# A complex feed-forward product by three real products in place of four, on one core

## The edit

The complex product is computed from three real products: m = (x_real + x_imag) A, r = x_real (B - A), i = x_imag (A + B); the imaginary half is m + r and the real half is m - i. GpSimd unfolds A, B - A and A + B into 768 x 1024 (6 slices, two row blocks of 512 columns side by side in each). VectorE adds the halves of the normalized rows; TensorE transposes 12 blocks; a tile is 6 slices x 6 = 36 matmuls into three banks, the third of them shared by all tiles. ScalarE copies m out of its bank, GpSimd adds it to both halves of x + bias, and VectorE adds r and subtracts i. The transposes of the next tile stand after the first of the three products. The weight slices of `ffn` and `att_h` are renumbered. The diff, cut to its core:

```diff
+    SUMS = 3
+    SUM_SLICES = SUMS * (H // 128) // 2
+    slices = [K, K, K, SUM_SLICES, K]
+    first_slice = [0, K, 2 * K, 3 * K, 3 * K + SUM_SLICES]
...
+        self.xsum = [Map(nc, GH_AT + u * 8 * 4 * P, "dense_ffn")(f"xsum{u}", [128, 2, 4, P], F32R) for u in range(2)]
...
+        if self.before is not None and self.index == d.UNFOLDED + 1 and k < self.before.count:
+            if k % 2 == 0:
+                act.wait_ge(self.before.used, k // 2 + 1)
+            else:
+                act.wait_ge(self.before.last_used, self.before.last_count - (d.SUMS - 1) + k // 2)
+        elif self.before is not None and k < self.before.count - 1:
             act.wait_ge(self.before.used, k + 1)
-        elif self.before is not None:
-
-            act.wait_ge(self.before.last_used, 2 * T)
+        elif self.before is not None and k == self.before.count - 1:
+            act.wait_ge(self.before.last_used, self.before.last_count)
         act.activation(d.wh[:, k, :], d.raw[:, n % d.SLOTS, :], ACT.Copy).then_inc(self.high, 1)
...
     def turned_free(self, eng):
 
-        eng.wait_ge(self.mean_scaled, 2 * (T - 1))
+        eng.wait_ge(self.mean_scaled, 2 * (T if self.after.result == "residual" else T - 1))
...
+    def bank(self, u, m):
+        return self.d.agg[1][1] if m == 2 else self.d.own[u][m]
...
+    def add_common(self, pool, t, u):
+        d = self.d
+        if self.result == "residual":
+            pool.wait_ge(self.biased_ready, t + 1)
+            pool.wait_ge(self.common_ready, t + 1)
+            both = d.biased[u][:, :].rearrange("p (j n) -> p j n", n=H)
+            pool.tensor_tensor(both, both, d.common[:, :].unsqueeze(1).broadcast_to([P, 2, H]), ALU.add).then_inc(self.common_added, 1)
...
+                self.add_common(pool, 1 + u, 1 - u)
...
-            then(pool.tensor_tensor(minus[:, :], zero[:, :].broadcast_to([128, H]), w_part[1][:, :], ALU.subtract))
+            then(pool.tensor_tensor(less[:, :], w_part[1][:, :], w_part[0][:, :], ALU.subtract))
+            then(pool.tensor_tensor(w_part[1][:, :], w_part[1][:, :], w_part[0][:, :], ALU.add))
...
-            for src, i, j in ((w_part[0], 0, 0), (w_part[0], 1, 1), (w_part[1], 0, 1), (minus, 1, 0)):
-                pool.dma_start(w_out[bass.ds(k * 128 + i * H, 128), j * H:(j + 1) * H], src[:, :]).then_inc(self.unfold_stored, 16)
+            for m, src in enumerate((w_part[0], less, w_part[1])):
+                pool.dma_start(w_out[bass.ds(pair * 128 + m * 2 * 128, 128), half * H:(half + 1) * H], src[:, :]).then_inc(self.unfold_stored, 16)
...
+    def common_of(self, act, t, u):
+        d = self.d
+        if self.result == "residual":
+            act.wait_ge(self.acc_ready, self.parts * t + 1)
+            act.wait_ge(self.common_added, t)
+            act.activation(d.common[:, :], self.bank(u, 0)[0:P, :], ACT.Copy).then_inc(self.common_ready, 1)
...
                 self.store_y(act, pair * 2 + u, u)
+                self.common_of(act, pair * 2 + (u + 1), 1 - u)
                 self.turn_high(act, pair * 2 + (u + 2), u, pair + 1)
                 self.result_high(act, pair * 2 + (u + 1), 1 - u)
         self.store_y(act, T - 2, 0)
+        self.common_of(act, T - 1, 1)
...
-        dve.tensor_scalar(self.xn_of(u)[:, :], d.x[u][:, :], d.moments[u][:, 0:1], d.rstd[u][:, 0:1],
-                          ALU.subtract, ALU.mult).then_inc(self.xn_ready, 1)
+        xn = self.xn_of(u)
+        ins = dve.tensor_scalar(xn[:, 0:D], d.x[u][:, :], d.moments[u][:, 0:1], d.rstd[u][:, 0:1],
+                                ALU.subtract, ALU.mult)
+        if self.result == "residual":
+            ins.then_inc(self.applied, 1)
+            dve.wait_ge(self.applied, t + 1)
+            ins = dve.tensor_tensor(xn[:, D:D + H], xn[:, 0:H], xn[:, H:D], ALU.add)
+        ins.then_inc(self.xn_ready, 1)
...
-                dve.tensor_tensor(d.ffn_y[u][:, cols], d.own[u][j][0:P, :], d.biased[u][:, cols], ALU.add).then_inc(self.y_ready, 1)
+                cols = slice((1 - j) * H, (2 - j) * H)
+                dve.tensor_tensor(d.ffn_y[u][:, cols], d.biased[u][:, cols], self.bank(u, j + 1)[0:P, :],
+                                  (ALU.add, ALU.subtract)[j]).then_inc(self.y_ready, 1)
...
+        for k in range(4 * self.parts):
             ins = pe.transpose(d.turned[k // 4][:, k % 4, :], self.xn_of(u)[:, k * 128:(k + 1) * 128], d.ident)
-            if k == K - 1:
-                ins.then_inc(self.turned_ready, 1)
+        ins.then_inc(self.turned_ready, 1)
...
+        def sum_slice(u, k):
+            m, r = k // 2, (2, 0, 1)[k // 2]
+            out = self.bank(u, m)[0:P, :]
+            for half in range(2):
+                c, cols = k % 2 * 2 + half, slice(half * H, (half + 1) * H)
+                high, low = (self.rows_in(u, part, r)[:, c, :] for part in range(2))
+                pe.matmul(out, high, d.wh[:, k, cols], start=c == 0, stop=False)
+                pe.matmul(out, high, d.wl[:, k, cols], start=False, stop=False)
+                ins = pe.matmul(out, low, d.wh[:, k, cols], start=False, stop=c == 3)
+            if k % 2:
+                ins.then_inc(self.acc_ready, 1)
+            return ins
+        def first_sums():
+            self.before.banks_free(pe, 0)
+            pe.wait_ge(self.xt_low, 1)
+            for k in range(self.w.count):
+                if k == self.w.count - 2:
+                    self.turn(pe, 1, 1, 0)
+                pe.wait_ge(self.w.low, k + 1)
+                sum_slice(0, k)
+        def sums(t, u, m, first):
+            if m < 2 and not first:
+                pe.wait_ge(self.y_ready, 2 * t - 3)
+            if m == 2:
+                pe.wait_ge(self.y_ready, 2 * t)
+            if m == 0:
+                pe.wait_ge(self.xt_low, t + 1)
+            for k in (2 * m, 2 * m + 1):
+                sum_slice(u, k)
+        def all_sums():
+            first_sums()
+            self.before.banks_free(pe, 1)
+            sums(1, 1, 0, True)
+            self.turn(pe, 2, 0, 1)
+            sums(1, 1, 1, True)
+            sums(1, 1, 2, True)
+            with pe.Fori(1, T // 2 - 1) as pair:
+                for u in range(2):
+                    t = pair * 2 + u
+                    sums(t, u, 0, False)
+                    self.turn(pe, t + 1, 1 - u, pair + u)
+                    sums(t, u, 1, False)
+                    sums(t, u, 2, False)
+            sums(T - 2, 0, 0, False)
+            self.turn(pe, T - 1, 1, T // 2 - 1)
+            sums(T - 2, 0, 1, False)
+            sums(T - 2, 0, 2, False)
+            last_sums()
+        def last_sums():
+            pe.wait_ge(self.y_ready, 2 * T - 5)
+            pe.wait_ge(self.xt_low, T)
+            for k in range(self.w.count):
+                if k == self.w.count // 2:
+                    self.after.turn(pe, 0, 0, 0)
+                if k == 4:
+                    pe.wait_ge(self.y_ready, 2 * T - 2)
+                ins = sum_slice(1, k)
+                if k % 2 == 0:
+                    ins.then_inc(self.w.used, 1)
```

More of the change, by code:

```diff
@@ L85, in __init__, with load_slice @@
         self.raw_loaded = [nc.alloc_semaphore(f"const_raw_loaded{i}") for i in range(self.SLOTS)]
-    def load_slice(self, eng, w, n):
+    def load_slice(self, eng, w, n, k):
         slot = n % self.SLOTS
-        rows = w[n % K * 128:(n % K + 1) * 128, :]
+        rows = w[k * 128:(k + 1) * 128, :]
         eng.dma_start(self.raw[:, slot, :], rows).then_inc(self.raw_loaded[slot], 16)
@@ L124, in __init__ @@
         self.agg = [[bank(f"agg{u}{j}") for j in range(2)] for u in range(2)]
-        self.turned = [self.agg[0][r][:, 0:4 * P].rearrange("p (k n) -> p k n", n=P) for r in range(2)]
+        self.turned = [bank[:, 0:4 * P].rearrange("p (k n) -> p k n", n=P) for bank in (*self.agg[0], self.agg[1][0])]
         local = Map(nc, RAW_AT, "dense")
@@ L152, in __init__ @@
         assert local.at <= HANDED_AT, local.at
+        self.xsum = [Map(nc, GH_AT + u * 8 * 4 * P, "dense_ffn")(f"xsum{u}", [128, 2, 4, P], F32R) for u in range(2)]
         local = Map(nc, GL_AT, "dense_ffn")
-        local.at = GL_AT + G_BYTES - 6 * 4 * D
+        local.at = GL_AT + G_BYTES - 7 * 4 * D
         self.ffn_bias = local("bias_row", [P, D])
         self.biased = [local(f"biased{u}", [P, D]) for u in range(2)]
-        self.xn = local("xn", [P, D])
+        self.xn = local("xn", [P, D + H])
+        self.common = local("common", [P, H])
         self.ffn_y = [local(f"y{u}", [P, D]) for u in range(2)]
     def load_slice(self, eng, n):
-        self.const.load_slice(eng, self.weights[n // K], n)
+        index = max(i for i, first in enumerate(self.first_slice) if first <= n)
+        self.const.load_slice(eng, self.weights[index], n, n - self.first_slice[index])
 class WeightSlices:
@@ L171, in __init__ @@
         self.d, self.index, self.before = d, index, before
+        self.first, self.count = d.first_slice[index], d.slices[index]
         self.next_unfolded = index + 1 == d.UNFOLDED
@@ L176, in convert @@
```

(103 more changed lines are left out.)

## The computation

```python
def _L0_ffn_ref(x, G1_R, G2_R, G1_I, G2_I, bias_real, bias_imag):
    W_real = _unfold_tt(G1_R, G2_R)          # einsum('abcd,cefg->abefdg') -> 512 x 512
    W_imag = _unfold_tt(G1_I, G2_I)
    x_real, x_imag = jnp.split(x, 2, axis=-1)
    out_real = x_real @ W_real.T - x_imag @ W_imag.T + bias_real
    out_imag = x_real @ W_imag.T + x_imag @ W_real.T + bias_imag
    return jnp.concatenate([out_real, out_imag], axis=-1)

x = x + _L0_gnn_ref(_layernorm(x), ...)      # two dense graph layers
x = x + _L0_ffn_ref(_layernorm(x), ...)      # the layer that is changed
x = x + _L1_gnn_ref(_layernorm(x), ...)      # attention
x = x + _L1_ffn_ref(_layernorm(x), ...)      # experts
```

## Where the time went without the edit

| what | value |
|---|---|
| time, median of 3 runs | 1577.46 us (1575.94 to 1581.39) |
| the profiled execution | 1579.92 us, its span 1578.3 us |
| TensorE busy over the span | 1486.5 us (94%) |
| stretch 752.0 to 888.6 us (`ffn`): TensorE, VectorE, ScalarE, GpSimd busy | 136.36, 70.97, 25.56, 34.33 of 136.60 us, granted clock 1.00 |
| TensorE's waits from 745 to 915 us | 0.2 us in all, once, for the normalized rows |
| GpSimd, sum of x and bias, 125x1024, x10 | 2391 / 2404 / 2781 ns (min, median, max) |
| ScalarE, high part, 128x500 | 586 ns each |
| ScalarE, scaled copy of a bank, 125x512 | 684 ns each |

### Profiler output for the unedited kernel

One profiled execution on the slowest core, in us unless ns is written; L12 is line 12 of the kernel. 1 busy time (PEld: TensorE's weight loads), 2 busy tenths in 40 slices (PEclk: granted clock), 3 DMA queues, 4 the chain that ended last, 5 costly groups with the idle time before them and its releaser, 6 DMA issues. The chain is left out here.

```text
span 1578.3 us, 24020 instructions
## 1 busy us (share of the span) xinstructions
PE 1486.5 (94%) x7498; PEld 1262.2 (80%) x7499; DVE 649.4 (41%) x1201; ACT 435.1 (28%) x678; POOL 409.8 (26%) x524
## 2 busy tenths in 40 slices
PE   4999999999999999999999999899994999989995
PEld 3677777777888877777788888899994999979995
DVE  8677731000222410001634756565548525452411
ACT  3222231000221310000210311255643446452421
POOL 1000001011147832222422000235322224342322
PEclk9999999999999999999999999989995999999998
DMA  5344475334365365443632410344452849675333
GB/s 178 127 144 155 140 260 166 103 110 136 121 228 199 140 205 163 136 145 121 206 105 82 134 39 27 88 111 125 118 191 66 286 96 267 197 232 145 83 83 72
DMA packets 66381, 226.01 MB, mean 143 GB/s; under 512 B 20853, under 2 KB 21705, under 8 KB 64155
## 3 DMA queue, kind: packets, MB, share of 16 engines
q1 hardware_dynamic: 48084, 159.37, 32.0%
q0 software_dynamic: 9856, 35.66, 9.5%
q10 hardware_dynamic: 8388, 30.29, 6.0%
HBM read 148.36 MB, written 76.93 MB: 143 GB/s over the span
## 5 line engine op out<-in xcount | busy, mean ns | idle before, releaser
L879 PE MATMUL dense_own<-wh,dense_xt 128*125 128x512 f32 x480 | 192.0, 400 | 0.0
L880 PE MATMUL dense_own<-wl,dense_xt 128*125 128x512 f32 x480 | 189.8, 395 | 0.0
L881 PE MATMUL dense_own<-wh,dense_xt 128*125 128x512 f32 x480 | 189.6, 395 | 0.0
L367 DVE TENSOR_TENSOR dense_y<-dense_own,dense_mean 125x512 f32<-125x512 f32 x40 | 25.9, 686 | 322.9 <-PE dense_own L410 319.7
L408 PE MATMUL dense_own<-wh,dense_xt 128*125 128x512 f32 x320 | 127.0, 397 | 4.8 <-DVE wl L199 4.8
L410 PE MATMUL dense_own<-wh,dense_xt 128*125 128x512 f32 x320 | 126.3, 395 | 0.0
L409 PE MATMUL dense_own<-wl,dense_xt 128*125 128x512 f32 x320 | 126.1, 394 | 0.0
L881 PEld LDWEIGHTS dense_own<-wh,dense_xt 128*125 128x125 f32 x480 | 89.0, 185 | 22.9
L332 ACT ACTIVATE dense_mean<-dense_agg,const_dinv 125x512 f32<-125x512 f32 x36 | 22.8, 684 | 303.6 <-PE dense_agg L402 301.8
L879 PEld LDWEIGHTS dense_own<-wh,dense_xt 128*125 128x125 f32 x480 | 88.9, 185 | 21.8
L880 PEld LDWEIGHTS dense_own<-wl,dense_xt 128*125 128x125 f32 x480 | 89.1, 186 | 21.5
(11 more groups left out here) (348 smaller groups left out, 3435.9 us busy)
## 6 DMA issues: line engine op xcount, KB each, us to landing
dense_xt<-xt SPq DMA_DIRECT2D x20, 1000.0 KB, 5.7
expert_up_raw<-in_gate_up_t SPq DMA_DIRECT2D x16, 1056.0 KB, 5.2
xt<-neigh_xt SPq DMA_DIRECT2D x10, 1000.0 KB, 6.0
xt<-dense_xt SPq DMA_DIRECT2D x10, 1000.0 KB, 4.3
dense_x<-x SPq DMA_DIRECT2D x20, 448.0 KB
const_raw<-in_w_self ACTq DMA_DIRECT2D x16, 512.0 KB, 7.8
expert_down_raw<-in_down_t SPq DMA_DIRECT2D x16, 512.0 KB, 5.4
expert_up_raw<-in_gate_up_t SPq DMA_DIRECT2D x8, 704.0 KB
```

The costliest lines, as they stand in the source:

```text
L367: dve.tensor_tensor(d.y[:, j * H:(j + 1) * H], d.own[u][j][0:P, :], d.mean[j][:, :], ALU.add).then_inc(self.y_ready, 1)
L879: pe.matmul(d.own[u][j][0:P, :], d.xt[u][:, 0, k, :], d.wh[:, k, cols], start=k == 0, stop=False)
L880: pe.matmul(d.own[u][j][0:P, :], d.xt[u][:, 0, k, :], d.wl[:, k, cols], start=False, stop=False)
L881: return pe.matmul(d.own[u][j][0:P, :], d.xt[u][:, 1, k, :], d.wh[:, k, cols], start=False, stop=k == K - 1)
```

## Forecast, written ahead of the run

TensorE was taken to bound the feed-forward stage: 27.8 us of products less 5.1 us of transposes saves 22.7 us, less 6.3 us for new waits at the stage's ends leaves 16.4 us saved: 1561 us, range 1554 to 1569.

## On the chip

New time over old: 0.9892, so faster.

The changed kernel takes 1560.64 us (median; 1558.62 to 1562.36) against 1576.84 us for the kernel before: ratio 0.9892, 95% interval 0.9877 to 0.9907, so 14.7 to 19.4 us less. The profiled execution took 1560.35 us, its span 1558.7 us.

The account below looks back on a forecast made before the run.

Parts of the forecast that it names:

- The main cause: Feed-forward stage, TensorE's queue: 120 products fewer save 27.8 us, 40 transposes more cost 5.1 us, 22.7 us saved over ten tiles.
- The round through the other engines: Feed-forward tiles: longest round through VectorE, GpSimd and ScalarE estimated at 9 to 9.7 us, so TensorE narrowly sets the pitch.
- The wait at the second tile: Start of feed-forward stage: normalization beside a GpSimd add, and the sum, come late by about 1.5 us.
- The strongest way to a slower kernel: Feed-forward stage: GpSimd's adds slow VectorE in every tile, round about 13 us, time 1583 us; chance of slower 0.02.
- The wait at the third tile: Start of feed-forward stage: the third tile's normalization and sum also come late by about 1.5 us.
- The wait ahead of attention: End of feed-forward stage: weight conversion queued behind ScalarE's copy, last tile 2.3 us shorter; attention's rows some 3 us late.

## Afterwards

### Why the prediction was right

The prediction was 1561 us (1554 to 1569), 16.4 us less than before; 1560.64 us were measured, 16.2 us less.

- **The main cause: 12 fewer of 48 matmuls per tile on an engine that has no idle time.** The prediction took 22.7 us from issue spacing, 27.8 us of matmuls less 5.1 us of transposes. Tiles fell from 12.04 to 9.71 us, 23.4 us over ten tiles; most of the 0.7 us more is that four further transposes cost 0.42 us a tile (1.44 - 1.02), not the 0.51 assumed. (The prediction put the tile at 12.2 us before; it was 12.04, and only the difference counts in its sum.) With a fourth matmul put into each product, and all else as changed, tiles took 12.41 us and the kernel 1581.92 us, 0.2% above the kernel before: the gain goes with the matmul count, not with the smaller weights or the new scheme. The reading that mattered was the starts: a matmul's length in the profile is 0.40 us, and 120 times that would have promised 48 us.
- **The round through the other engines stays just under TensorE's pace.** This is the way from a tile's transposes through ScalarE, VectorE and GpSimd to the next normalized rows. It was put at 9 to 9.7 us; results of successive tiles came 9.54 us apart while the stage was late and later 9.21 to 9.26 us, against 9.71 us of TensorE's work. The normalized rows of the fourth tile were ready 0.2 us before their transposes, those of the last two tiles 1.4 and 1.8 us. One round took 10.20 us (ScalarE's two stores ahead of it 1.78 us, at the other tiles 0.8 to 1.1), and there TensorE stood 0.1 us. By these numbers a further cut of TensorE's work in this stage would soon meet that round.
- **The wait at the second tile** was put at 1.5 us and was 1.89 us (1.65 more than before), for the reason named: normalization at 2.90 us and sum at 2.73 us beside GpSimd's adds, 0.81 and 0.69 us with those adds held back, and no wait there. The strongest way to a slower kernel, such slowing in every tile, did not come: from the third tile on the same two operations take 0.81 and 0.69 us, since GpSimd starts on its adds only after VectorE's results, and the row split and the statistics that do run beside the adds keep their 1.26 and 1.28 us.
- **The wait at the third tile**, also put at 1.5 us, was 0.34 us: over-sized, though TensorE's slow work ahead of it hid part. With only ScalarE's last copy queued later, the second tile waited 2.11 us, the clock stayed full behind it, and the third tile waited 0.80 us.
- **The wait ahead of attention** was put at some 3 us and was 3.09 us. The reason named, weight conversion queued behind ScalarE's copy, is not the whole: GpSimd's add for the last tile also held up VectorE's first two weight splits, 3.79 us in place of 2.38 before. With the copy, and so the add, moved behind the first conversions the splits took 2.36 us and the wait was 0.89 us, but 1.39 us came back one tile later. Between two runs that both kept the full clock, one with the copy early and one with it late, attention's first to third transposes came only 0.5 us closer, 25.71 us apart in place of 26.24.
- **The step that was missing: the clock after a wait.** Behind the two waits TensorE ran at half its clock, 1.2 of 2.4 GHz, and in the profiled run that cost 1.7 and 1.2 us. Against it stand two terms that were set too pessimistically, 0.7 us of pace and 0.9 us of waits (6.3 assumed, 5.4 found): 22.7 - 6.3 = 16.4 us was foretold for the stage, and 15.05 us were found there. That the time agrees to 0.4 us is luck; that it lies in the range is not.

What stays open: how much of the wait ahead of attention is ScalarE's order and how much GpSimd's add, which moved together. The clock's share is known for the profiled run alone, and the median of all runs is 16.2 us lower, with an interval of 14.7 to 19.4 us, too wide to hold these terms against one by one.

### What to carry to other kernels

Cost a removed matmul by the distance between starts, not by its length, and subtract what the trade adds to the same queue: here a quarter of the products gave 2.3 us of a 12 us tile. When the bottleneck stage gets shorter, look at both its ends, where the next stage's weights and rows were prepared in its shadow, and at the first tile or two, where the adds of a helper engine meet VectorE's critical operations; hold back adds that nobody waits for yet. At every new wait of TensorE allow for a lower clock behind it, and credit a mended wait only with what it gains between runs of equal clock.

### What the runs showed of the hardware

- **VectorE and GpSimd hold each other up by whole operations, but not in all of them.** Here are GpSimd's rows of the changed kernel, and one of VectorE's:

```profile
761.38 2.40 POOL L620 TENSOR_TENSOR dense_ffn_biased<-dense_x,dense_ffn_bias_row 125x1024 f32<-125x1024 f32 x1
763.75 2.81 POOL L629 TENSOR_TENSOR dense_ffn_biased<-dense_ffn_biased,dense_ffn_common 125x1024 f32<-125x1024 f32 x1
...
779.85 2.42 POOL L629 TENSOR_TENSOR dense_ffn_biased<-dense_ffn_biased,dense_ffn_common 125x1024 f32<-125x1024 f32 x1
...
779.95 1.26 DVE L848 TENSOR_TENSOR dense_xt<-dense_agg,dense_xt 128x500 fp32r<-128x500 f32 x2 [2.59 <-ACT dense_xt L739]
```

  The normalization (2.90 us) that starts at 761.44, just behind the first, ends 0.56 us after it, and the sum of halves (2.73 us) that starts at 764.37 ends 0.54 us after the second: each takes about its own length or less once GpSimd is done. With the adds held back it was GpSimd that lost: its add, started just after a VectorE weight split, took 3.30 us instead of 2.40. The Trainium skill ("SBUF — State Buffer", "SBUF: two separate sides") describes the pair of ports that the two share as an exclusive lock, held for the whole instruction by a GpSimd operation or by a VectorE operation that runs in a two-port mode or has two inputs in SBUF. These rows agree: the sum of halves and the weight split have two inputs in SBUF and were held up, while the row split at 779.95, one of whose inputs lies in PSUM, took 1.26 us for two beside the add, as without one.
- **The same wait does not always cost the clock.** In the changed kernel the granted clock was 0.55 for 2.24 us after 1.89 us of waiting, and 0.50 for 2.69 us after 3.09 us. With GpSimd's early adds held back the same 3.09 us, and with ScalarE's copy queued later a 2.11 us wait, were followed by work at 1.00. The Trainium skill ("TensorE: Matmul & The Clock Gate", "What's actually happening" in Part 1) says that the number of matmuls at the low clock when a kernel starts varies from run to run of the same kernel. These four waits lie in the middle of three kernels and vary too; no run here shows why.
- **A fourth matmul per product cost 0.225 us** ((12.41 - 9.71) / 12), about what the others cost (0.23 us from start to start), though its length in the profile is 0.40 us.
